# Feed-forward sorting on VectorE: parts placed by a table of weights instead of by an even split of pieces

**Trace summary.** How to read it: one execution, slowest core, us unless ns; L and a number is a source line. 1 busy time by engine, 2 the same in 40 slices (tenths; PEclk the granted TensorE clock), 3 DMA queues, 4 the chain that set the end, 5 groups by cost and what they waited for, 6 DMA issues and landing times.

```text
span 2101.3 us, 27899 instructions
## 1 busy us (share of the span) xinstructions
PE 1659.5 (79%) x6978; PEld 584.6 (28%) x6978; DVE 1664.3 (79%) x8835; ACT 867.7 (41%) x1595; POOL 565.3 (27%) x1015
## 2 busy tenths in 40 slices
PE   2769998899998888888888887888877866866342
PEld 2422233233332223322233232322222222222111
DVE  3134735566679999989898999899889789899996
ACT  0001652455554545444454445454544352442211
POOL 4010010110212332323241423233232232234443
PEclk9995998799999999999999999999999796975555
DMA  1021120211211101202030202120200020000000
GB/s 41 20 56 30 27 41 26 46 33 54 47 26 51 43 15 22 55 27 41 1 77 16 51 1 46 36 51 21 46 6 26 1 46 6 26 1 10 1 11 10
DMA packets 35514, 62.64 MB, mean 30 GB/s; under 512 B 9652, under 2 KB 10520, under 8 KB 35352
## 3 DMA queue, kind: packets, MB, share of 16 engines
q1 hardware_dynamic: 35352, 60.87, 12.2%
HBM read 39.35 MB, written 20.97 MB: 29 GB/s over the span
## 4 chain that ended last, share of the span: by engine, by line
DVE 45%; PE 40%; issue 5%; ACT 4%; DMA 3%; SPq 2%; POOL 0%; POOLq 0%; ACTq 0%; DVEq 0%
DVE mx L862 13%; DVE simr L809 7%; PE PS L1099 7%; PE PS L1034 6%; PE PS L1052 6%; PE PS L1062 5%; DVE srt L814 5%; DVE srt L803 4%; DVE candr L841 3%; DVE candr L829 3%; DMA part_scratch<-parts 2%; PE PS L991 2%; DVE top L823 2%; DVE top L834 2%; PE PS L1109 1%
## 5 line engine op out<-in xcount | busy, mean ns | idle before, releaser
L862 DVE TENSOR_REDUCE mx<-PS 128x1 f32<-128x512 f32 x1024 | 665.4, 680 | 226.3 <-PE PS L1034 223.7
L653 ACT ACTIVATE P<-PS 128x512 f32<-128x512 f32 x1024 | 567.7, 593 | 384.7 <-PE PS L1052 380.6
L1034 PE MATMUL PS<-Ks,Qs 128*128 128x512 bf16 x1024 | 419.7, 413 | 113.6 <-DVE mx L862 81.8
L1052 PE MATMUL PS<-Qs,Ks 128*128 128x512 bf16 x1024 | 410.0, 407 | 30.3 <-ACT P L653 27.3
L1062 PE MATMUL PS<-P,vt 128*32 128x512 f32 x2048 | 294.3, 649 | 0.0
L991 PE MATMUL PS<-sim_w,TC 128*128 128x512 f32 x256 | 180.3, 794 | 94.9 <-ACT sim L617 94.1
L1052 PEld LDWEIGHTS PS<-Qs,Ks 128*128 128x128 bf16 x1024 | 104.2, 104 | 416.7 <-ACT P L653 260.9
L809 DVE MATCH_REPLACE8 simr<-srt,sim 128x64 f32<-128x64 f32 x1024 | 200.3, 208 | 0.0
L1034 PEld LDWEIGHTS PS<-Ks,Qs 128*128 128x128 bf16 x1024 | 102.2, 101 | 319.2 <-DVE mx L862 229.5
L1099 PE MATMUL PS<-Y,conv_t 65*64 65x512 f32 x576 | 151.9, 679 | 2.1 <-POOL Y L567 2.1
L814 DVE MAX8 srt<-simr 128x8 f32<-128x64 f32 x1024 | 139.2, 209 | 0.0
(11 more groups left out here) (159 smaller groups left out, 1902.1 us busy)
## 6 DMA issues: line engine op xcount, KB each, us to landing
part_scratch<-parts SPq DMA_DIRECT2D x48, 256.0 KB, 3.7
Qs<-part_scratch SPq DMA_DIRECT2D x96, 128.0 KB
Ks<-part_scratch SPq DMA_DIRECT2D x96, 128.0 KB
X<-in_x SPq DMA_DIRECT2D x8, 512.0 KB, 3.6
t_scratch<-T SPq DMA_DIRECT2D x8, 512.0 KB, 2.6
T_res<-t_scratch SPq DMA_DIRECT2D x8, 512.0 KB, 4.0
X_res<-in_x SPq DMA_DIRECT2D x8, 512.0 KB, 4.9
out_dram<-late SPq DMA_DIRECT2D x16, 256.0 KB, 2.0
```

What stands on the lines that cost most here:

```text
L653: act.activation(P[:, d % 2, n % HEADS, :], PS[:, ST[n % 2], :], ACT.Exp, scale=float(HD) ** -0.5).then_inc(p_ready, 1)
L862: dve.tensor_reduce(mx[:, half, it, h, kh:kh + 1], PS[:, MX[n % 2], :], AX.X, ALU.max).then_inc(mx_done, 1)
L1034: pe.matmul(PS[:, MX[n % 2], :], Qs[o % 2][:, h, q0:q0 + 128], Ks[o % 2][:, h, kh * HALF:(kh + 1) * HALF], start=True, stop=True).then_inc ...
L1052: pe.matmul(PS[:, ST[n % 2], :], Ks[s][:, h, 128 * c:128 * c + 128], half_of(Qs[s][:, h, :], half), start=True, stop=True).then_inc(st_rea ...
```

**Timings so far.**

| | before |
|---|---|
| time, median of 3 | 2091.1 us (2089.17 to 2101.29) |
| the profiled execution, its own time | 2103.1 us |
| its span in the trace | 2101.3 us |
| VectorE busy | 1664.3 us (79%) |
| TensorE busy | 1659.5 us (79%) |
| ScalarE busy | 867.7 us (41%) |
| GpSimd busy | 565.3 us (27%) |
| mean granted clock of TensorE | 0.876 |

**Reference program.**

```python
def _L0_conv_ref(x, ...):          # B, N, F, HEADS = 8, 2, 32, 4; C = 64
    t = cbs(x, cv1_w, cv1_bn, 0)
    ys = [t[:, :C], t[:, C:]]
    for i in range(N):
        yi = ys[-1]
        z = cbs(yi, m_cv1_w[i], m_cv1_bn[i], 1)
        z = bot_attention(z, m_qkv_w[i], m_rw[i], m_rh[i])   # softmax(q (k + r)^T / 4) v over 1024 pixels
        z = silu(bn_eval(conv2d(z, m_cv2_w[i], 0), m_cv2_bn[i]))
        ys.append(yi + z)
    return cbs(concatenate(ys, axis=1), cv2_w, cv2_bn, 0)

def _L0_ffn_ref(x, W_q, keys, down_embed, up_embed):   # HEADS, NUM_KEYS, TOPK = 8, 64, 16
    q = (x @ W_q).reshape(b, n, 2, HEADS, DIM_KEY).transpose(2, 0, 1, 3, 4)
    sim = einsum('pbnhd,hkpd->pbnhk', q, keys)
    sx, ix = top_k(sim[0], TOPK)
    sy, iy = top_k(sim[1], TOPK)
    all_scores = (sx[..., :, None] + sy[..., None, :]).reshape(b, n, HEADS, TOPK * TOPK)
    scores, pk_idx = top_k(all_scores, TOPK)
    h = gelu(einsum('bnd,bnhkd->bnhk', x, down_embed[pk_idx]))
    h = softmax(scores) * h
    return einsum('bnhk,bnhkd->bnd', h, up_embed[pk_idx])

x = x + _L0_conv_ref(_ln_c(x), ...)
t = _to_tokens(x)
t = t + _L0_ffn_ref(_ln_t(t), ...)
```

**Modification.** Only the placing of VectorE's parts (and with it of the pieces on the other engines) changes; the functions that compute stay as they are. A table `PART_WORK` gives each part a weight, `STAGE_WORK` gives one to the stage steps on VectorE, and `other_work` adds those of the row maximum, of `negated_parts` and of the normalisation for each quarter (turn) of a tick. For each image `level` finds the height up to which its 80 parts fill the quarters of its ticks, and deals the parts out in order, one after the other, to the quarter where the middle of each comes to lie. The first part's tick becomes the piece's tick on the other engines. The 30 parts behind the last image go one to a quarter. The helpers that were further down (`scores_at`, `rows_at`, `project_at` and others) moved up unchanged.

```diff
-        PIECE_AT, LAST_AT, OUT_AT = {}, {}, {}
-
-        def piece_tick(u, p):
-            f = min(u // TILES, B - 1)
-            return SORT_AT[f] + (5 * (u - TILES * f) + p) * (SORT_AT[f + 1] - SORT_AT[f]) // (5 * TILES)
-
-        for u in range(ALL + 3):
-            for p in range(5):
-                PIECE_AT.setdefault(piece_tick(u, p), []).append((u, p))
...
+        PIECE_AT, LAST_AT, OUT_AT, TURNS = {}, {}, {}, {}
+        PART_WORK = {(0, 0): 101, (0, 1): 101, (1, 0): 155, (1, 1): 155, (2, 0): 101, (2, 1): 101,
+                     (3, 0): 89, (3, 1): 142, (4, 0): 89, (4, 1): 218}
+        STAGE_WORK = {("chain", "conv", 1): 70, ("chain", "qk", 0): 70, ("chain", "qk", 1): 70,
+                      ("close", "close", 0): 146, ("close", "close", 1): 146, ("close", "mean", 0): 70,
+                      ("close", "mean", 1): 70, ("close", "var", 0): 20, ("open", "mean", 0): 70,
+                      ("open", "mean", 1): 70, ("open", "var", 0): 20, ("open", "norm", 0): 70,
+                      ("open", "norm", 1): 70, ("open", "cv1", 0): 70, ("open", "cv1", 1): 70}
+
+        def other_work(tick, turn):
+
+            work = 70 if scores_at(tick) else 0
+            if turn == 0 and tick - 1 in STAGE:
+                work += STAGE_WORK.get(STAGE[tick - 1][:3], 0)
+            if turn == 0 and rows_at(tick):
+                work += 120
+            if turn == 1:
+                work += sum((97, 70, 70)[step] for q, step in project_at(tick))
+            return work
+
+        def level(parts, ticks):
+
+            turns = [(tick, turn) for tick in ticks for turn in range(4)]
+            base = [other_work(*t) for t in turns]
+            total = sum(PART_WORK[p, part] for u, p, part in parts)
+            low, high = 0.0, float(total + max(base))
+            for _ in range(60):
+                mid = (low + high) / 2
+                if sum(max(0.0, mid - b) for b in base) < total:
+                    low = mid
+                else:
+                    high = mid
+            k, room, done = 0, max(0.0, high - base[0]), 0
+            for u, p, part in parts:
+                middle = done + PART_WORK[p, part] / 2
+                while k + 1 < len(turns) and room < middle:
+                    k += 1
+                    room += max(0.0, high - base[k])
+                TURNS.setdefault(turns[k], []).append((u, p, part))
+                done += PART_WORK[p, part]
+
         for f in range(B):
-            tick, taken = piece_tick(TILES * f + TILES + 2, 0), {t - 3 for t in HALF_AT} | {t + n for t in HALF_AT for n in (8, 9, 10)}
+            level([(u, p, part) for u in range(TILES * f, TILES * f + TILES) for p in range(5) for part in range(2)],
+                  range(SORT_AT[f], SORT_AT[f + 1]))
+        for n in range(30):
+            TURNS.setdefault((SORT_AT[B] + n // 4, n % 4), []).append((ALL + n // 10, n // 2 % 5, n % 2))
+        for (tick, turn), steps in sorted(TURNS.items()):
+            for u, p, part in steps:
+                if part == 0:
+                    PIECE_AT.setdefault(tick, []).append((u, p))
+        FIRST_OF = {piece: tick for tick, pieces in PIECE_AT.items() for piece in pieces}
+        for f in range(B):
+            tick, taken = FIRST_OF[TILES * f + TILES + 2, 0], {t - 3 for t in HALF_AT} | {t + n for t in HALF_AT for n in (8, 9, 10)}
             for p in range(5):
                 tick += 1
...
-                pieces, tiles = PIECE_AT.get(tick, []), scores_at(tick)
-                steps = [(u, p, part) for u, p in pieces for part in range(2)]
+                tiles = scores_at(tick)
                 for turn in range(4):
                     for n in tiles[turn:turn + 1]:
                         row_max(n)
-                    for u, p, part in steps[turn * len(steps) // 4:(turn + 1) * len(steps) // 4]:
+                    for u, p, part in TURNS.get((tick, turn), ()):
                         piece(u, p, part)
```

More of the change, by code:

```diff
@@ L314, in build @@
         SORT_AT.append(SORT_AT[-1] + 20)
-        PIECE_AT, LAST_AT, OUT_AT = {}, {}, {}
-        def piece_tick(u, p):
-            f = min(u // TILES, B - 1)
-            return SORT_AT[f] + (5 * (u - TILES * f) + p) * (SORT_AT[f + 1] - SORT_AT[f]) // (5 * TILES)
-        for u in range(ALL + 3):
-            for p in range(5):
-                PIECE_AT.setdefault(piece_tick(u, p), []).append((u, p))
-        for f in range(B):
-            tick, taken = piece_tick(TILES * f + TILES + 2, 0), {t - 3 for t in HALF_AT} | {t + n for t in HALF_AT for n in (8, 9, 10)}
[L326 to L332, removed]
         FIRST_AT = {SORT_AT[0] - 2: 0, SORT_AT[0] - 1: 1}
@@ L337, in last_before @@
             return sum(t < tick and p in steps for t, (f, p) in LAST_AT.items())
-        TICKS = range(min(STAGE), max(max(PIECE_AT), max(LAST_AT)) + 1)
         STACK_READS = 16 * 2 * len(Q_PART) + 16
@@ new lines, in build @@
+        FIRST_OF = {piece: tick for tick, pieces in PIECE_AT.items() for piece in pieces}
+        for f in range(B):
+            tick, taken = FIRST_OF[TILES * f + TILES + 2, 0], {t - 3 for t in HALF_AT} | {t + n for t in HALF_AT for n in (8, 9, 10)}
+            for p in range(5):
+                tick += 1
+                while p > 0 and tick in taken:
+                    tick += 1
+                LAST_AT[tick] = (f, p)
+                if p in (2, 4):
+                    OUT_AT[tick] = (f, p // 2 - 1)
@@ L389, in _ @@
+        TICKS = range(min(STAGE), max(max(PIECE_AT), max(LAST_AT)) + 1)
         @block.sync
```

**Outcome.** The kernel now needs 1.5% more time.

| | before | after |
|---|---|---|
| time, median | 2090.65 us (2089.17 to 2101.29, 4 runs) | 2127.15 us (2118.55 to 2130.65, 4 runs) |
| ratio after to before | | 1.0149, 95% interval 1.0104 to 1.0193 |
| the profiled execution's span | 2101.3 us | 2125.7 us |
| VectorE busy | 1664.3 us | 1664.6 us |
| TensorE busy | 1659.5 us | 1648.0 us |

The change makes the kernel slower by 1.5%. VectorE does the same work in the same busy time; only its idle time grew.

The account below looks back on a forecast made before the run. VectorE sets the time, it and TensorE holding each other up over two score buffers. Half the maxima's wait, -35 us, against 14 us more normalisation waits made net -21 us, 1%: 2070 us, range 2036 to 2106 us.

Parts of the forecast that it names:

- What bounds the kernel: Between 620 and 1860 us: VectorE sets the time, waiting only about 108 of 1240 us; TensorE waits 71.8 us for maxima.
- Levelling halves the maxima's wait, -35 us: Row maxima, 620 to 1860 us: evening out VectorE's parts takes half of their 69.8 us wait for score matmuls, -35 us.
- VectorE will go on waiting at the convolution: Convolution steps: each holds TensorE 4.44 us in one piece, the weights know VectorE alone, so part of the wait stays.
- The normalisation's waits grow by 14 us: Second quarter: three normalisation steps push out the covering part; their waits of 7.6, 10.3 and 6.7 us grow 14 us together.
- The strongest way to the other side: Normalisation steps wait about 0.8 us each, over 50 us, kernel about 2110 us; slower by over 1% had chance 0.19.
- Nothing is won behind the last attention: After the last attention: VectorE is busy 59 of 60 us, four parts a tick stay as they are, no gain.

**Why the prediction was wrong.**

The prediction was 2070 us, faster by 1%, with a range of 2036 to 2106 us; the kernel took 2127.15 us, slower by 1.5%.

**What bounds the kernel: right.** The prediction called VectorE and TensorE two engines that work in order, share two score buffers and hold each other up. VectorE's busy time did not change (1664.3 and 1664.6 us), and the loss is waits between these two.

**"Levelling halves the maxima's wait, -35 us": wrong in sign, and the step that failed.** It took the uneven ticks for loss, with VectorE running out of scores in the light ones. In the kernel before, the 32 ticks of the first four images without a stage step on TensorE, 16 of which hold only 2.02 us of parts, have 0.8 us of idle time together; of the 66.5 us over all 127 ticks, 50.8 us stand at the two convolution steps, the opening's matmul and the first closing step. Between 620 and 1860 us the maxima's wait for score tiles rose from 69.8 to 109.2 us. The old ticks were uneven, but in step with TensorE: their period of four ticks fitted the attention's sixteen, and a tick full of parts, 5.12 us of them, stood at the second convolution. The levelled one has 2.68 us there on average, because the table counts VectorE's own work in that tick and knows nothing of the 3.65 us that TensorE's convolution step takes there. VectorE's idle time in seven second-convolution ticks went from 7.3 to 25.4 us, in eight ticks of the opening's matmul from 14.2 to 25.4 us, and over the 127 ticks from 66.5 to 117.3 us. When the levelling also counted TensorE's steps, the first four images took 897.5 us instead of 928.9 us. With the sorting of the old kernel begun two ticks earlier, in the same pattern, it took 2118.5 us instead of 2093.86 us, and VectorE's idle time in the 127 ticks was 90.0 us; but at a granted clock of 0.861 to 0.863 instead of 0.871 to 0.892, so that run does not show that place counts by itself.

**"VectorE will go on waiting at the convolution": seen, and not followed.** The prediction noted that the weights know VectorE alone and a convolution holds TensorE 4.44 us. It counted that as a gain not made; it had to ask how many parts stand there before and after, which the two schedules tell without a run.

**TensorE's wait for ScalarE's copy: missed.** The table deals out VectorE's parts, but the tick of a piece's first part is the piece's tick on all engines. So it parted pieces 0 and 1, which make the two halves of a tile's similarities, in 28 of the 32 tiles of the first four images, and the second half of the similarities, which needs ScalarE's copy of the first half, came to stand in mid-tick, ahead of a score tile. TensorE's wait ahead of that matmul went from 17.1 to 50.0 us between 620 and 1620 us. The Trainium skill, in "TensorE: Matmul & The Clock Gate" (Part 2, "Step-by-step: what each phase is for"), says that only weight loads are pulled ahead and matmuls stay in program order; the trace agrees: during a wait of 1.66 us for the copy TensorE ran no matmul, and VectorE then stood 1.85 us without a score tile. A like wait put into the old kernel (45.8 us of it between 620 and 1620 us) took it from 2092.03 to 2118.23 us, at no lower a clock.

**"The normalisation's waits grow by 14 us": right in direction, too large.** They went from 24.6 to 29.0 us, 4.4 us; no row stood behind the 14 us, or the 0.8 us a step, that the prediction put on them. The strongest way to the other side, over 50 us of such waits, did not occur; the slower outcome came by another way, and the chance of 0.19 given to it was too low.

**"Nothing is won behind the last attention": nearly right.** Behind the last tick with score tiles VectorE's idle time fell by 3.8 us only. The stretch itself took 298.5 us instead of 292.0 us, as 10.3 us more of VectorE's work falls into it. That four parts a tick stay there as they are was wrong: the table puts three to five.

**The later images: the only place where levelling gained.** Between the 128th tick of sorting and the last tick with score tiles the changed kernel took 307.8 us instead of 331.8 us; VectorE's busy time there is 9.7 us shorter, which is work that comes later now, and its idle time 14.3 us (29.3 instead of 43.6 us). An image's 40 pieces there fall on 27 ticks and not on 32, so the old pattern did not repeat in step with TensorE, and it parted pieces 0 and 1 in 5 of 8 tiles itself. One wait of VectorE for the hidden-layer matmuls, 8.1 us, is in that stretch before and not after, and the granted clock was also higher (0.87 instead of 0.84); how much each gave was not taken apart. Together this stretch and the end set off 17.4 of the 52.1 us lost in the first four images.

**The main cause, as the runs show it:** the table is level for VectorE alone, and so loses two things that the old schedule had in step with other engines: parts beside TensorE's long steps, and the second half of the similarities at the tick's end. The first four images took 928.9 us instead of 876.8 us. With only the second half moved back they took 921.8 us, with only TensorE's steps added to the levelling 897.5 us, and with both 891.6 us, 37.3 of the 52.1 us back. As a whole the kernel took 2123.96, 2114.66 and 2084.46 us (ratios to the kernel before 1.0159, 1.0138 and 0.9969, 0.9942 to 0.9997; that of the change is 1.0149). The first two cannot be told from the change by their intervals. They ran at a granted clock lower by 0.015 and 0.010 in the mean than the changed kernel. If a clock of 0.001 is worth 1.4 us, an estimate from the kernel before at 0.872 and 0.889 (2105.65 and 2082.36 us), this hides about 21 and 13 us of what each gave back.

**What stays open.** Of the loss in the first four images 14.8 us are left with both edits, and their cause is not known; the kernel with both is as fast as the one before because its other stretches are faster. Why the granted clock is lower in several of these kernels, and whether their order brings it about, was not tested. With the old ticks and the table used only inside each tick the kernel took 2124.37 us instead of 2092.03 us. Its idle time in the first four images rose by 17.1 us, nearly all at the convolutions, where the parts stand in other quarters against TensorE's step; that is about half of its loss. Its granted clock was also lower (0.865 to 0.875, where the kernel before had 0.872 to 0.889 beside it), and how much each is worth was not taken apart.

**What to carry to other kernels.**

When two engines feed each other through a few buffers, a schedule that is level for one of them is not level for the pair: weigh each slot by both engines, and before moving work list how much of it stands beside each long step of the other engine, in the old and in the new schedule. When one engine's piece is moved to another slot, follow its counterparts on every other engine and ask what now stands ahead of what in their order. When one suspected cause is taken away and the time does not move, look at the stretch in which it acts and at the granted clock before ruling it out: with the second half of the similarities moved back the first four images were 7.1 us shorter and the mean clock 0.015 lower, while the median moved by 3.2 us only.

**What the runs showed of the hardware.**

One kernel's time goes with TensorE's granted clock from run to run. The kernel before took 2105.65 us at a mean of 0.872 and 2082.36 us at 0.889, in runs on one chip; these 23.3 us are more than half of the 36.5 us that the change cost.

A kernel in which TensorE waits less was not granted more. Between 600 and 1560 us, first the changed kernel, then the one with both edits:

```profile
600.00:1560.00 960.00, 786.24 (x3522) 273.38 (x3521) 836.61 (x4465) 446.03 (x823) 275.51 (x503) 0.94 0.15 34
```

```profile
600.00:1560.00 960.00, 833.62 (x3617) 289.72 (x3615) 870.24 (x4674) 454.58 (x845) 284.98 (x529) 0.91 0.15 34
```

The second runs 95 more matmuls in the same time and is busier by 47 us, at a granted clock of 0.91 instead of 0.94, that is with more of the stretch at 1.2 GHz instead of 2.4 GHz. Moving only the second half of the similarities back gave 0.91 too. The lower clock should take back part of what the shorter waits give; why it is granted less there was not tested.
